# FP32R halves for the query and output weights of the second cross attention, weight centring moved into an earlier stage

### Which function is being tuned?

```python
ln_out = _ln(hidden_states, ln_w, ln_b)
...
core = _gqa(q, k, v).reshape(b, s, nh * d)
qx = _fp8_linear_pertensor(ln_out, wqx, wqx_scale, qx_in_scale).reshape(b, s, g, hpg, d)
qx = _ln(qx, qxln_w, qxln_b)
kvx = jnp.einsum('bsi,oi->bso', cond, w_kv_x)
kx, vx = jnp.split(kvx, 2, axis=-1)
kx = _ln(kx.reshape(b, sc, g, d), kxln_w, kxln_b)
xout = _gqa(qx, kx, vx.reshape(b, sc, g, d)).reshape(b, s, nh * d)
cat = jnp.concatenate([core, xout], axis=-1)
catq = _div_clamp_fp8(cat, proj_smooth)      # clip to 448, bf16, then fp8 and back
return jnp.einsum('bsi,oi->bso', catq, wproj) * (proj_in_scale * proj_w_scale)
# _fp8_linear_pertensor: xq = _div_clamp_fp8(x, in_scale); (xq * in_scale) @ wq.T * w_scale
```

### Which lines change?

The query weights (`wq`) and output weights (`wo`) of the second cross attention are kept as two FP32R tiles each: the upper one is a copy rounded to FP32R, the lower one the remainder. Each product of float32 becomes two FP32R matmuls into the same bank. The tokens and heads, which hold fp8 values, become FP32R tiles; the input scale moves from the tokens into the query weights, and both quantisations run on bf16 tiles with fewer steps, the tokens' reading PSUM directly. Centring of the query and key weights moves into `product_attention`, in twelve pieces on VectorE, and goes through DRAM. `Yc` becomes a DRAM tensor, stored tile by tile and fetched again into `ysum`. To make room the squares keep five buffers instead of eight, the broadcast last row one instead of two, and the output weights arrive in two halves that are split during the first tile. The diff, cut:

```diff
-        wq = sb("wq", [P, HC, NH * HD])
+        if L1:
+            queries, yc = after
+            wq = [sb("wq_upper", [P, HC, NH * HD], F32R), sb("wq_lower", [P, HC, NH * HD], F32R)]
+            wo = [sb("wo_upper", [P, NH, H], F32R), sb("wo_lower", [P, NH, H], F32R)]
+        else:
+            wq = sb("wq", [P, HC, NH * HD])
+            wo = sb("wo", [P, NH, H])
...
-        wo = sb("wo", [P, NH, H])
...
-        xnT = sb("xnT", [P, HC, P])
+        xnT = sb("xnT", [P, HC, P], F32R if L1 else F32)
...
-        sq = sb("sq", [P, G, SE])
+        SQ = min(G, 5)
+        sq = sb("sq", [P, SQ, SE])
...
-        oT = sb("oT", [P, NH, P])
         if L1:
-            qa = sb("qa", [P, 2 * NH * S])
+            with nc.sbuf_tensor(n + "wo_raw", [P, NH // 2, H], F32) as wo_raw:
+                pass
+        oT = sb("oT", [P, NH, P], F32R if L1 else F32)
+        if L1:
             qb = sb("qb", [P, 2 * NH * S], BF16)
             qe = sb("qe", [P, 2 * NH * S], BF16)
-            qm = sb("qm", [P, 2 * NH * S])
-            xa = sb("xa", [P, H])
             xb = sb("xb", [P, H], BF16)
             xe = sb("xe", [P, H], BF16)
-            xm = sb("xm", [P, H])
             ysum = sb("ysum", [P, H])
...
+        if L1:
+            raw_queries = (kT[:].rearrange("p g k -> p (g k)")[:, 0:NH * HD],
+                           pcT[:].rearrange("p h b r -> p (h b r)"))
...
+            if L1:
+                for c in range(HC):
+                    sp.dma_start(raw_queries[c], queries.wq[c * P:(c + 1) * P, :]).then_inc(query_weights, 16)
+            else:
+                sp.dma_start(wq[:], d["wq"].rearrange("(c p) n -> p c n", p=P)).then_inc(query_weights, 16)
                 sp.dma_start(bq[:], d["bq"]).then_inc(query_bias, 16)
-            sp.dma_start(wk[:], d["wk"].rearrange("(c p) n -> p c n", p=P)).then_inc(key_weights, 16)
+            sp.dma_start(wk[:], (queries.wk if L1 else d["wk"]).rearrange("(c p) n -> p c n", p=P)
+                         ).then_inc(key_weights, 16)
...
+            def load_core_output(t):
+                sp.wait_ge(x_added.sem, x_added.before(t, 1))
+                sp.dma_start(ysum[:], yc[t]).then_inc(yc_in.sem, 16)
+            def load_out_weights(z):
+                if z:
+                    sp.wait_ge(out_split, z)
+                sp.dma_start(wo_raw[:], d["wo"].rearrange("(z h p) n -> z p h n", p=P, z=2)[z]
+                             ).then_inc(out_weights, 16)
...
+                if L1 and not first:
+                    load_core_output(i - 1)
                 for b in range(BT):
+                    if L1 and first and b == 2:
+                        load_out_weights(1)
...
-            sp.dma_start(wo[:], d["wo"].rearrange("(h p) n -> p h n", p=P)).then_inc(late_weights, 16)
+            if L1:
+                load_out_weights(0)
+            else:
+                sp.dma_start(wo[:], d["wo"].rearrange("(h p) n -> p h n", p=P)).then_inc(late_weights, 16)
...
-                    m = pe.matmul(QB[k][:, :], xnT[:, c, :], wq[:, c, k * 512:(k + 1) * 512],
-                                  start=c == 0, stop=c == HC - 1)
+                    if L1:
+                        for j in range(2):
+                            m = pe.matmul(QB[k][:, :], xnT[:, c, :], wq[j][:, c, k * 512:(k + 1) * 512],
+                                          start=c == 0 and j == 0, stop=c == HC - 1 and j == 1)
+                    else:
+                        m = pe.matmul(QB[k][:, :], xnT[:, c, :], wq[:, c, k * 512:(k + 1) * 512],
+                                      start=c == 0, stop=c == HC - 1)
...
-                    m = pe.matmul(PC[1][:, 0:H], oT[:, h, :], wo[:, h, :], start=h == 0, stop=h == NH - 1)
+                    if L1:
+                        for j in range(2):
+                            m = pe.matmul(PC[1][:, 0:H], oT[:, h, :], wo[j][:, h, :], start=h == 0 and j == 0,
+                                          stop=h == NH - 1 and j == 1)
+                    else:
+                        m = pe.matmul(PC[1][:, 0:H], oT[:, h, :], wo[:, h, :], start=h == 0, stop=h == NH - 1)
...
                 if L1:
-                    pe.wait_ge(queries_centred, k + 1)
+                    pe.wait_ge(queries_split, k + 1)
...
+            def split_out(z):
+                act.wait_ge(out_weights, 16 * (z + 1))
+                act.activation(wo[0][:, 8 * z:8 * z + 8, :], wo_raw[:], ACT.Copy).then_inc(out_upper, 1)
...
-                    if g == 1 and s == 0 and nxt:
+                    if g == 1 and s == 0 and nxt and not L1:
                         copy_tokens(i + 1)
...
+                if L1 and cur and not prev and s in (1, 3):
+                    split_out(s // 2)
...
-            copy_tokens(0)
+            if L1:
+                for k in range(4):
+                    at = slice(k * 512, (k + 1) * 512)
+                    for c in range(HC):
+                        if k == 0 and c == 0:
+                            act.wait_ge(query_weights, 16 * HC)
+                        a = act.activation(wq[0][:, c, at], raw_queries[c][:, at], ACT.Copy)
+                    a.then_inc(queries_upper, 1)
+            else:
+                copy_tokens(0)
...
-            if L1:
-                wide = wk[:].rearrange("p c (h e) -> p (c h) e", e=HD)
-                mean = kmean[:].unsqueeze(2).to_broadcast([P, HC * G, HD])
-                pool.wait_ge(key_means, 1)
-                pool.tensor_tensor(wide, wide, mean, ALU.subtract).then_inc(keys_centred, 1)
...
+                then(dve.tensor_tensor(lnw[:], vecs[:, 0:2], inv_in[:], ALU.mult))
+                then(dve.tensor_tensor(lnb[:], vecs[:, 2:4], inv_in[:], ALU.mult))
...
-            def centre_queries(k):
-                w = wq[:, :, k * 512:(k + 1) * 512].rearrange("p c (h e) -> p c h e", e=HD)
-                mean = wmean[:, :, 4 * k:4 * k + 4]
-                then(dve.tensor_reduce(mean, w, AX.X, ALU.add))
-                then(dve.tensor_scalar(mean, mean, 1.0 / HD, None, ALU.mult))
-                dve.tensor_tensor(w, w, mean.unsqueeze(3).to_broadcast([P, HC, 4, HD]), ALU.subtract
-                                  ).then_inc(queries_centred, 1)
-            def key_weight_means():
-                dve.wait_ge(key_weights, 16)
-                then(dve.tensor_reduce(kmean[:], wk[:].rearrange("p c (h e) -> p (c h) e", e=HD), AX.X, ALU.add))
-                dve.tensor_scalar(kmean[:], kmean[:], 1.0 / HD, None, ALU.mult).then_inc(key_means, 1)
+            def split_queries(k):
+                at = slice(k * 512, (k + 1) * 512)
+                dve.wait_ge(queries_upper, k + 1)
+                for c in range(HC):
+                    w = dve.tensor_tensor(wq[1][:, c, at], raw_queries[c][:, at], wq[0][:, c, at], ALU.subtract)
+                w.then_inc(queries_split, 1)
+            def split_out(z):
+                dve.wait_ge(out_upper, z + 1)
+                dve.tensor_tensor(wo[1][:, 8 * z:8 * z + 8, :], wo_raw[:], wo[0][:, 8 * z:8 * z + 8, :], ALU.subtract
+                                  ).then_inc(out_split, 1)
...
             def quantise_tokens(t):
-                wide = lambda x: x[:].rearrange("p (c t) -> p c t", c=HC)
+                dve.wait_ge(xt_done.sem, xt_done.now(t, 1))
+                for c in range(HC):
+                    w = dve.tensor_scalar(xb[:, c * P:(c + 1) * P], PC[1][:, c * P:(c + 1) * P], lnw[:, c:c + 1],
+                                          lnb[:, c:c + 1], ALU.mult, ALU.add)
+                w.then_inc(xt_copied.sem, 1)
                 dve.wait_ge(xt_copied.sem, xt_copied.now(t, 1))
-                for c in range(HC):
-                    w = dve.tensor_scalar(lnT[:, c, :], lnT[:, c, :], vecs[:, c:c + 1], vecs[:, 2 + c:3 + c],
-                                          ALU.mult, ALU.add)
-                w.then_inc(xq_steps.sem, 1)
+                dve.tensor_scalar(xb[:], xb[:], FP8_MAX, -FP8_MAX, ALU.min, ALU.max).then_inc(xq_steps.sem, 1)
+            def round_tokens(t):
                 dve.wait_ge(xq_steps.sem, xq_steps.now(t, 1))
-                dve.tensor_tensor(wide(xa), lnT[:], inv_in[:].unsqueeze(2).to_broadcast([P, HC, P]), ALU.mult
+                dve.tensor_scalar(xe[:].bitcast(U16), xb[:].bitcast(U16), 0x7F80, None, ALU.bitwise_and
                                   ).then_inc(xq_steps.sem, 1)
                 dve.wait_ge(xq_steps.sem, xq_steps.now(t, 2))
-                dve.tensor_scalar(xb[:], xa[:], FP8_MAX, -FP8_MAX, ALU.min, ALU.max).then_inc(xq_steps.sem, 1)
-            def round_tokens(t):
-                wide = lambda x: x[:].rearrange("p (c t) -> p c t", c=HC)
+                dve.tensor_scalar(xe[:], xe[:], FP8_SMALLEST, FP8_ROUND_BF16, ALU.max, ALU.mult
+                                  ).then_inc(xq_steps.sem, 1)
                 dve.wait_ge(xq_steps.sem, xq_steps.now(t, 3))
-                dve.tensor_scalar(xe[:].bitcast(U16), xb[:].bitcast(U16), 0x7F80, None, ALU.bitwise_and
```

(149 more changed lines are left out.)

54 lines of the change are left out of this document (31 added, 23 removed).

### Where does the old version spend its time?

The page is one execution under the profiler, slowest core; times in us unless marked ns, Lnnn a source line. Parts: engine busy times, 40 slices in busy tenths (PEclk is TensorE's granted clock), DMA queues, the critical chain, the costliest instruction groups (busy, mean ns, idle before and its releaser), DMA issues. The chain is left out here.

```text
span 3756.0 us, 75463 instructions
## 1 busy us (share of the span) xinstructions
PE 3468.4 (92%) x25760; PEld 2295.1 (61%) x25760; DVE 2306.6 (61%) x5644; ACT 1871.6 (50%) x5135; POOL 81.3 (2%) x133
## 2 busy tenths in 40 slices
PE   7999999999979989888886999999999999987799
PEld 4666666666653345566763666666666666665555
DVE  4555555555541146588876777777777777766832
ACT  4656566565636642266653544545444444534421
POOL 0000000000000000000000000000000000000000
PEclk9999999999999999999997999999999999998899
DMA  4111111111110010000002111111111111101000
GB/s 134 51 42 50 42 50 50 42 50 42 51 59 7 1 67 28 11 1 0 0 1 93 43 34 42 34 42 34 42 34 34 42 34 42 35 26 48 1 9 14
DMA packets 111935, 137.48 MB, mean 37 GB/s; under 512 B 11216, under 2 KB 90704, under 8 KB 110672
## 3 DMA queue, kind: packets, MB, share of 16 engines
q1 hardware_dynamic: 111824, 136.04, 11.3%
HBM read 133.65 MB, written 2.36 MB: 36 GB/s over the span
## 5 line engine op out<-in xcount | busy, mean ns | idle before, releaser
L393 PE MATMUL x_Kb<-x_cT,x_wk 128*128 128x257 f32 x3072 | 769.3, 385 | 12.1 <-ACT x_sq L646 8.8
L393 PEld LDWEIGHTS x_Kb<-x_cT,x_wk 128*128 128x128 f32 x3072 | 556.0, 191 | 183.5 <-issue 93.6
L430 PE MATMUL x_PC<-x_pT,x_cn 128*128 128x512 f32 x1024 | 473.7, 605 | 4.0 <-DVE x_pT L931 0.8
L666 ACT ACTIVATE x_pr<-x_pr,x_ntop 128x257 f32<-128x257 f32 x512 | 261.1, 510 | 303.5 <-DVE x_ntop L911 162.9
L646 ACT ACTIVATE x_sq<-x_Kb 128x257 f32<-128x257 f32 x512 | 195.7, 382 | 305.2 <-DVE x_kT L894 300.3
L430 PEld LDWEIGHTS x_PC<-x_pT,x_cn 128*128 128x128 f32 x1024 | 184.5, 190 | 243.0 <-issue 241.0
L894 DVE TENSOR_SCALAR x_kT<-x_Kb,x_vecs 128x257 f32<-128x257 f32 x512 | 244.2, 482 | 96.5 <-PE x_Kb L393 90.9
L412 PE MATMUL x_Sb<-x_kT,x_qT 128*32 128x257 f32 (+1 forms) x4096 | 275.6, 383 | 4.9 <-DVE x_pr L914 3.3
L672 ACT ACTIVATE x_pr<-x_pr,x_rps 128x257 f32<-128x257 f32 x512 | 241.3, 500 | 47.4 <-DVE x_rps L924 47.1
L377 PE MATMUL x_PC<-x_wq,x_xnT 128*128 128x512 f32 x512 | 242.7, 608 | 11.8 <-DVE x_wq L819 8.9
L931 DVE COPY x_pT<-x_PTb 128x512 f32<-128x512 f32 x256 | 176.6, 690 | 118.7 <-PE x_PTb L422 116.7
(11 more groups left out here) (299 smaller groups left out, 5645.0 us busy)
## 6 DMA issues: line engine op xcount, KB each, us to landing
x_cT<-in_ctxT SPq DMA_DIRECT2D x128, 257.0 KB, 2.8
x_cn<-in_ctx SPq DMA_DIRECT2D x128, 256.0 KB, 3.0
x_last<-x_last_row SPq DMA_DIRECT2D x128, 256.0 KB, 3.8
x_wq<-in_x_wq SPq DMA_DIRECT2D x2, 2048.0 KB, 7.8
x_wo<-in_x_wo SPq DMA_DIRECT2D x2, 2048.0 KB, 15.6
e_w<-in_e_w SPq DMA_DIRECT2D x3, 1152.0 KB, 7.7
c_staged_heads<-in_c_wqk SPq DMA_DIRECT2D x2, 1536.0 KB, 9.6
x_last_row<-x_last_rows SPq DMA_DIRECT2D x128, 2.0 KB
```

What stands on the lines that cost most here:

```text
L393: m = pe.matmul(Kb[j % 2][:, 0:SE], wk[:, c, g * HD:(g + 1) * HD], cT[:, b, c, :], start=c == 0, stop=c == HC - 1)
L430: m = pe.matmul(PC[h][:, :], cn[:, b, c, h * P:(h + 1) * P], pT[:, c, :], start=c == 0, stop=c == KC - 1)
L666: act.activation(pr[:, v, :], pr[:, v, :], ACT.Exp, bias=ntop[:, u:u + 1], scale=1.0 if L1 else -1.0, accum_out=ps[:, u:u + 1]).then_inc(e ...
```

### What were the times without the change?

| what | value |
|---|---|
| time, median of 3 runs | 3761.35 us (3760.2 to 3762.09) |
| the profiled execution's own time | 3757.82 us |
| its span | 3756.0 us |
| PE busy over the span | 3468.4 us, 92% |
| VectorE (DVE) busy | 2306.6 us, 61% |
| ScalarE (ACT) busy | 1871.6 us, 50% |
| second cross attention, from its first DMA to its last output | about 1987 to 3396 us |

### What did the forecast say?

The prediction took TensorE to bound the kernel where the change acts. Its terms, 98 - 25 + 18 + 8 - 7 = 92, plus a little from shorter head steps, made 95 us saved: 3666 us, range 3638 to 3700.

### Did it help?

Change in run time: -2.2%.

| | before | after |
|---|---|---|
| time, median | 3761.23 us (3760.2 to 3762.09) | 3678.93 us (3676.37 to 3683.64) |
| span of the profiled execution | 3756.0 us | 3679.5 us |
| PE busy | 3468.4 us | 3373.0 us |
| DVE busy | 2306.6 us | 2266.2 us |
| ACT busy | 1871.6 us | 1870.3 us |

The ratio of after to before is 0.9783 (95% interval 0.977 to 0.9795): 82.3 us less.

What follows compares the result with a forecast made beforehand.

Steps and rivals of the forecast that it cites:

- TensorE bounds the stage, and it loses 6.1 us of work per tile, 98 us in all: Second cross attention, steady part: PE busy 1309.8 of 1372.5 us; cheaper query and output matmuls save 98 us over 16 tiles.
- The output pieces save in full: Two output pieces per tile, about 3.45 us each before: nothing waits behind them, so their whole saving reaches the end.
- About half of the query pieces' saving turns into waits: Ahead of the sum of squares of keys 4 to 7: about half of 3.1 us becomes waits, -25 us.
- The shorter quantisations give 18 us back: VectorE's token rounding, holding up first scores, shrinks some 2 us, the heads' about as much per pair: 18 us back.
- The start of the stage is 8 us shorter and the stores to DRAM cost 2 to 3: Stage start, 37.5 us, loses centring but gains the split: 8 us less; DRAM stores and their wait cost 2 to 3.
- Splitting the output weights in tile 0 costs 4 us: Tile 0 of the second cross attention: splitting the output weights there costs 4 us.
- Centring in the product-key stage is free: Product stage: the centring moved there falls on an idle VectorE; no cost was entered in the sum.
- The strongest other side, that each freed microsecond becomes a wait: Rival: fixed order turns all freed time into waits, extra splitting and DRAM round trips show, 3772 us; slower given 0.02.
- the shorter head steps: Second cross attention: a little more saved by shorter head steps, taking the forecast sum from 92 to 95 us.

### Why was the prediction right, and where two of its terms were off?

The main cause is the FP32R pairs on TensorE, in a stage that TensorE bounds. With both weights put back in float32, so that their splitting goes too, and all else kept, the kernel took 3732.7 us instead of 3678.9; before it was 3761.2. So 53.8 of the 82.3 us come from FP32R, net of the splitting, and 28.5 from the rest. Between the changed kernel's profile and a second one of the kernel before, in which TensorE's clock behaved alike in the product-key stage, the 82.0 us between the spans (3761.5 and 3679.5) divide so. Gained were 0.9 us up to the last core output, 7.7 at the start of the stage (37.2 to 29.5 us), 77.8 between the first and the last output of the stage, and 0.6 after it. Lost were 2.4 us to the wait on the last store to DRAM and 2.6 from the first key projection to the first output, where the output weights are split.

- **TensorE bounds the stage, and it loses 6.1 us of work per tile, 98 us in all.** Right. With the query weights alone in float32 (3694.4 us) PE is busy for 3.01 us more of a tile, with the output weights alone (3716.4 us) for 3.09, together the 6.1 us. PE's whole busy time fell by 6.45 us per tile and by 96 us in the stage; the other 0.34 us are gone already with both weights in float32, so they are not FP32R's. The tile was said to take about 81 us; it took 84.77, of which PE was busy 82.00. The sum does not use that figure. The one price not seen in a row before, 256 columns in FP32R, was estimated at 0.125 us and measured 0.12.

- **The output pieces save in full.** Right, 3.09 us of each tile: the tile is 82.46 us with float32 output weights and 79.37 with the FP32R pairs. From the first output to the last that is 46.3 us (1203.1 against 1156.8), the largest single piece.

- **About half of the query pieces' saving turns into waits.** The mechanism was right, the size was off, and this is the step that missed most: about three quarters are lost. Of the 3.01 us of query work saved per tile, 2.24 became waits ahead of the second of a sequence's two sums of squares, 1.19 us in slot 0 and 1.04 in slot 1 (the first two of a tile's four sequences), and 0.77 remained. The prediction took slot 0 alone as evidence: there PE started 0.13 us after ScalarE's last square. But 0.13 us lies between the two also where PE has waited for over 1 us, so the slack in slot 0 was nil; in slot 1 the distance was 0.59 us and the slack 0.46. An even split was a guess, and the slacks give a sum. In the changed kernel with the query weights in float32 they are 0.32 us (the shorter token quantisation makes this chain shorter) and 0.45 us. Each slot saves 1.5 us of query work, all beyond the slack is waited, and 0.32 and 0.45 us together are the 0.77 that remained. With the long token quantisation put back the wait in slot 0 is 1.49 us: nothing of the saving is left there. The five buffers for the squares in place of eight are not the cause: from 2170 to 3250 us, over 13 tiles, the squares waited 1.9 us in all for one to come free.

- **The shorter quantisations give 18 us back.** Near in size, but by luck. With both weights in float32 the tile is 1.52 us under before (83.24 against 84.76), 19.4 us from the first output to the last. The prediction had the token rounding shrink by some 2 us and the heads' by about as much per pair, and gave no step from there to 18. Measured from the transposes to the last step, the tokens' chain went from 6.46 to 5.42 us, 1.0 less, and the three shortened steps of a pair of heads went from 2.58 to 1.52 us, 1.1 less. With the long token quantisation alone put back (3692.6 us) the tile grew by 0.74 us. Of the 1.52 us the tokens make about 0.4 by the waits that went away, and the rest is argued, not shown, to be the heads' and the query copies'. The Trainium skill's page "VectorE: DVE Perf Modes", in the section "What auto-detection actually checks", says that a two-source operation takes its packed mode only where every tensor is 16-bit. This trace agrees: the add over 1024 columns took 1.21 us into float32 and 0.67 us into bf16, and the token add 0.43 and 0.29; the last subtraction, bf16 into FP32R, stayed at 0.43.

- **The start of the stage is 8 us shorter and the stores to DRAM cost 2 to 3.** Right in size: 7.7 and 2.4 us. The start is no shorter or longer with float32 weights (29.4 to 30.0 us in all kernels with the change), so it is not FP32R's; that it is the centring is argued, as no run puts that alone back.

- **Splitting the output weights in tile 0 costs 4 us.** Too little: about 10. A copy on ScalarE and the subtraction on VectorE behind it take 4.2 us in series, twice, and as the order of both engines' programs is fixed, each does nothing for the keys during its part. PE then idled 3.43 and 4.10 us, and the key projections behind each gap (x8) took 2.95 and 3.79 us instead of 1.90 to 2.00. The granted clock over 2100 to 2120 us, behind the second one, reads 0.83. Without the splits the stretch to the first output was 6.9 us shorter, although its output piece was 3.1 us longer.

- **Centring in the product-key stage is free.** Right, but the first profile seemed to say otherwise. Its product-key stage was 4.3 us longer than before (208.2 against 203.9 us), at a granted clock of 0.74 instead of 1.00 over 20 us. Moving the weight loads left the clock at 0.74, and a second profile of the kernel before showed 0.74 too, and 208.0 us. So the fall does not need the change. All six profiles with the change have it and one of two without; whether the change makes it more frequent is open.

- **The strongest other side, that each freed microsecond becomes a wait.** It is true of the query pieces for three quarters. The splits (10 us) and the stores (2.4 us) showed as well, but not the rest: the output pieces saved in full.

The two terms that were off are most of the 12.9 us between the predicted 3666 and the measured 3678.9 us. The forecast left some 26 us of the queries' saving (3.2 us a tile, less 25 in all) and 14.7 remained, 12.1 between the first and the last output and 2.6 ahead of the first (9.1 and 4.1 by the kernel with the query weights alone in float32); the splits cost 6 us more. The other way, the output pieces gave 49.4 us, 3.1 of them ahead of the first output, where 2.9 a tile were forecast, 46 in all, and 1.5 us lie ahead of the stage and behind it, where the forecast had nothing. The sum of the prediction's terms is 92; it added 3 more for the shorter head steps, which the 18 held already. The quantisations and all that went with them gave 21.1 us, 19.4 and 1.7 ahead of the first output, so these 3 came true by luck.

### What carries over to other kernels?

A piece of work that is made cheaper on the bounding engine pays by what stands behind it in that engine's order. Read the slack of the next wait on another engine, at every place where the cheaper piece stands: the distance from that engine's last instruction, less the distance that is there even when the bounding engine has waited (0.13 us here). The piece gains as much as there is slack, 0.32 and 0.45 us of 1.5 us each here, until that chain is shortened too, while a piece with a chain long done behind it pays in full. One-off work put one part behind the other into the fixed programs of two engines stalls all that they feed: here 4.2 us of copy and subtraction became 3.4 to 4.1 us of idle TensorE, each time, and matmuls at a low clock after it. Before a few microseconds in an untouched stage are put down to a change, profile the kernel before twice.

### What did the runs show of the hardware?

TensorE's granted clock fell to 0.50, the lower of its two levels (1.2 of 2.4 GHz), for about ten microseconds while PE was busy, and it did so in one of two profiles of one and the same kernel. The rows are of that second profile of the kernel before; PE is busy in all of each stretch. Just ahead of the fall, between 1140.5 and 1143.2 us, PE had paused twice, for 0.76 and 0.82 us; the profile without the fall has the same two pauses.

```profile
1144.00:1148.00 4.00, 4.00 (x24) 0.72 (x16) 0.00 (x0) 2.60 (x6) 0.00 (x0) 0.50 0.00 0
1148.00:1152.00 4.00, 4.00 (x18) 0.94 (x11) 0.00 (x0) 2.06 (x4) 0.00 (x0) 0.50 0.00 0
1152.00:1156.00 4.00, 4.00 (x19) 0.90 (x18) 0.00 (x0) 1.24 (x3) 0.00 (x0) 0.78 0.00 0
```

It costs 4.1 us of that stage (203.9 to 208.0 us between the first and the last matmul of its second product). Ahead of it, in every profile, PE had been idle for 14 us at the stage's border and had then begun at 0.50. The Trainium skill's page "TensorE: Matmul & The Clock Gate", Part 1, calls the clock's rise after a start variable from run to run. The two profiles agree as far as the rise goes: the clock over 1128 to 1132 us reads 0.64 in the one without the fall and 0.50 in the one with it. All seven profiles with the fall read 0.50 over these 4 us. Whether the fall hangs on the later rise, and why, stays open.

An FP32R matmul of 256 columns starts every 0.12 us, with a weight load ahead of each, half of the 0.23 us of 512 columns: the weight loads do not show in the pace at either size.
